# Interleaving the two output halves of each layer's matmuls in a five-layer recurrent tanh stack

**Profile.** How to read it: one execution, slowest core, us unless ns; L and a number is a source line. 1 busy time by engine, 2 the same in 40 slices (tenths; PEclk the granted TensorE clock), 3 DMA queues, 4 the chain that set the end, 5 groups by cost and what they waited for, 6 DMA issues and landing times.

```text
span 917.1 us, 12967 instructions
## 1 busy us (share of the span) xinstructions
PE 903.3 (98%) x4055; PEld 750.2 (82%) x4055; DVE 694.4 (76%) x720; ACT 691.1 (75%) x960; POOL 3.3 (0%) x84
## 2 busy tenths in 40 slices
PE   6999999999999999999999999999999999999997
PEld 5888888888888888888888888888888888888886
DVE  3688777787786877778687787777778678777785
ACT  5378888877677888877776888887767688888873
POOL 1000000000000000000000000000000000000000
PEclk9899999999999999999999999999999999999998
DMA  3000000000000000000000000000000000000000
GB/s 124 1 1 1 0 0 0 0 24 1 0 1 13 0 0 0 0 0 23 0 0 0 11 0 0 0 0 0 0 0 0 11 0 0 0 0 0 0 0 12
DMA packets 6327, 5.11 MB, mean 6 GB/s; under 512 B 412, under 2 KB 6312, under 8 KB 6312
## 3 DMA queue, kind: packets, MB, share of 16 engines
q1 hardware_dynamic: 6144, 4.92, 1.7%
q10 hardware_dynamic: 168, 0.01, 0.0%
HBM read 3.88 MB, written 1.05 MB: 5 GB/s over the span
## 4 chain that ended last, share of the span: by engine, by line
PE 98%; DVE 1%; DMA 1%; ACT 0%; issue 0%; SPq 0%
PE ps L169 95%; PE ps L346 1%; PE ps L252 1%; DMA x_rows<-in_r_x_dram 1%; PE ps L264 1%; ACT tgt L479 0%; PE ps L297 0%; DVE g L650 0%; DVE t_lo L619 0%; PE ps L237 0%; ACT u_sb L417 0%; DVE h_hi L654 0%; PE ps L303 0%; DVE h_lo L656 0%; DVE t_hi L617 0%
## 5 line engine op out<-in xcount | busy, mean ns | idle before, releaser
L169 PE MATMUL ps<-t_lo,w_hi 128*128 128x512 f32 x1264 | 493.6, 391 | 0.2 <-DVE t_lo L554 0.2
L169 PE MATMUL ps<-t_hi,w_hi 128*128 128x512 f32 x1264 | 492.4, 390 | 0.0
L169 PE MATMUL ps<-t_hi,w_lo 128*128 128x512 f32 x1264 | 492.3, 389 | 0.0
L479 ACT ACTIVATE tgt<-ps,bias,down_tab 128x512 f32<-128x512 f32 x372 | 282.4, 776 | 84.8 <-PE ps L169 84.7
L619 DVE SCALAR_TENSOR_TENSOR t_lo<-tgt,up_tab,t_hi 128x1024 fp32r<-128x1024 f32 x186 | 238.9, 1284 | 112.0 <-ACT t_hi L489 107.7
L169 PEld LDWEIGHTS ps<-t_hi,w_lo 128*128 128x128 f32 x1264 | 237.6, 188 | 50.0
L169 PEld LDWEIGHTS ps<-t_hi,w_hi 128*128 128x128 f32 x1264 | 237.7, 188 | 49.4
L169 PEld LDWEIGHTS ps<-t_lo,w_hi 128*128 128x128 f32 x1264 | 237.7, 188 | 49.4 <-DVE t_lo L554 0.6
L479 ACT ACTIVATE tgt<-ps,bias 128x512 f32<-128x512 f32 x254 | 173.1, 687 | 99.5 <-PE ps L169 99.3
L619 DVE SCALAR_TENSOR_TENSOR t_lo<-tgt,t_hi 128x1024 fp32r<-128x1024 f32 x126 | 154.4, 1225 | 66.7 <-ACT t_hi L489 63.3
L479 ACT ACTIVATE tgt<-u_sb,bias,ramp_tab 128x512 f32<-128x512 f32 x124 | 93.7, 805 | 0.1
(11 more groups left out here) (58 smaller groups left out, 158.3 us busy)
## 6 DMA issues: line engine op xcount, KB each, us to landing
x_rows<-in_r_x_dram SPq DMA_DIRECT2D x4, 512.0 KB, 3.5
w_rows<-in_L_rec_Ws_dram SPq DMA_DIRECT2D x5, 256.0 KB, 6.3
out_dram<-y_sb SPq DMA_DIRECT2D x4, 256.0 KB, 2.2
w_in_rows<-in_L_rec_W_in_dram SPq DMA_DIRECT2D x1, 256.0 KB, 4.5
head_rows<-in_L_rec_W_head_dram SPq DMA_DIRECT2D x1, 128.0 KB, 5.9
b_head_all<-in_L_rec_b_head_dram SPq DMA_DIRECT2D x1, 64.0 KB, 5.1
w_scale<-in_L_rec_scales_dram ACTq DMA_DIRECT2D x1, 2.5 KB, 4.2
bias_rows<-in_L_rec_b_in_dram ACTq DMA_DIRECT2D x1, 1.0 KB
```

The costliest lines, as they stand in the source:

```text
L169: last = nc.tensor.matmul(out, w[:, k, cols], v[:, k, :], start=(start and k == 0 and i == 0), stop=(k == HB - 1 and i == len(ops) - 1), s ...
L479: nc.scalar.activation(tgt[l][:, parity, o, :], source, ACT.Tanh, bias=bias[:, 1 + l, o:o + 1], scale=scale).then_inc(tanh_done[l], 1)
```

**Timings so far.**

| | us | share of the span |
|---|---|---|
| median of 3 runs (918.52 to 918.81) | 918.78 | |
| span of the profiled execution | 917.1 | |
| TensorE matmul busy (4055 instructions) | 903.3 | 98% |
| TensorE weight load busy (4055) | 750.2 | 82% |
| VectorE busy (720) | 694.4 | 76% |
| ScalarE busy (960) | 691.1 | 75% |
| chain that ended last, TensorE's part | | 98%, line 169 alone 95% |

**Task.**

```python
B, IN, H, OUT, L = (1024, 256, 256, 128, 5)      # x has 2048 rows, steps = 30
x_emb = x @ W_in.T + b_in
Wsc = Ws * scales[:, None, None]
h0 = jnp.zeros((L, x.shape[0], H), x.dtype)
def step(h, _):
    pre = jnp.concatenate([x_emb[None], h[:-1]], axis=0)
    tgt = jnp.tanh(jnp.einsum('lbi,loi->lbo', pre, Wsc) + bs[:, None, :])
    h_new = (1.0 - ALPHA) * h + ALPHA * tgt      # ALPHA = 0.5
    return (h_new, None)
h_final, _ = jax.lax.scan(step, h0, None, length=steps)
return h_final[-1] @ W_head.T + b_head
```

**Modification.** In a layer the loop over the output halves moves innermost. Before: six passes for half 0, then six for half 1. After: each pair of weights part and moving tile is used for half 0 and at once for half 1, so that two passes in a row have the same moving operand, different weights and different PSUM banks. Both halves' `mm_done` come from the last two passes, and the wait for the old tanh of both halves stands ahead of the first pass. The products for t0, u and the head are as they were.

```diff
             def layer(l, c, w, first, parity):
                 n = wave_number(c, w)
                 pe.wait_ge(split_done[l - 1], n + 1)
-                for o in range(HB):
-                    if not (isinstance(n, int) and n == 0):
-                        pe.wait_ge(tanh_done[l], 2 * n + o - 1)
-                    passes(ps[:, Z_BANK[l] + o, :], w_hi[:, l], w_lo[:, l], t_hi[l - 1][:, parity],
-                           t_lo[l - 1][:, parity], o, first).then_inc(mm_done[l], 1)
+                if not (isinstance(n, int) and n == 0):
+                    pe.wait_ge(tanh_done[l], 2 * n)
+                hi, lo = t_hi[l - 1][:, parity], t_lo[l - 1][:, parity]
+                ops = [(w_hi, lo), (w_hi, hi), (w_lo, hi)]
+                for k in range(HB):
+                    for i, (weights, moving) in enumerate(ops):
+                        for o in range(HB):
+                            end = k == HB - 1 and i == len(ops) - 1
+                            last = nc.tensor.matmul(ps[:, Z_BANK[l] + o, :], weights[:, l, k, o * P:(o + 1) * P],
+                                                    moving[:, k, :], start=(first and k == 0 and i == 0), stop=end,
+                                                    skip_group_check=True)
+                            if end:
+                                last.then_inc(mm_done[l], 1)
```

**Effect.** New time over old: 1.0037, so close to no change.

The changed kernel takes 922.19 us (median of 6 runs, 921.56 to 922.22), the kernel before 918.73 us in the same comparison (918.52 to 918.81). The ratio is 1.0037, 95% interval 1.0024 to 1.0049: 3.46 us more. The profiled execution of the changed kernel took 922.03 us, with a span of 920.2 us.

What follows compares the result with a forecast made beforehand. TensorE was taken to bound the kernel (98% of the span). Terms 0.46, 1.1 and 0.9 us summed to +2.5 us, plus 0.5 us for chunk seams: 918.8 + 3.0 = 921.8 us, range 917.5 to 925.5.

Steps and rivals of the forecast that it cites:

- two terms that were too large: The 0.9 us for the run's start and the 0.5 us for the chunk seams.
- The spacing stays: TensorE's steady part: passes stay 0.2268 us apart, since the old order already holds each kind of step.
- The way to a faster kernel: All 3,744 passes: alternating banks saves 0.005 us each, 19 us, giving about 900 us; faster by over 0.2%: chance 0.12.
- Steady rounds hide the later handover: Layer 1's t_lo to layer 2's product: some 2.6 us free, under 1 us asked, so no cost.
- The chunk seams: Seams between chunks, with no idle TensorE before: an estimated 0.5 us more.
- The start, 0.9 us: Start of the run: shared columns wait twice for a layer's whole chain, 2 x 0.46 = 0.9 us.
- The final product's start, 0.46 us: End of the run: TensorE starts on t_lo without slack, so the later second tanh adds 0.46 us.
- From the last pass to the head, 1.1 us: Last layer: first half reaches tanh, VectorE and head 1.13 us later; VectorE's steps end about that much later, 1.1 us.

**Why the prediction was right.**

The forecast was 3.0 us slower, 921.8 us, and 922.19 us was measured. The direction and its mechanism, a later handover that shows only where the pipeline is thin, held. That the sum came out so near is in part luck: two terms that were too large (1.4 us together) met two that were too small (1.5 us together).

The main cause of the measured outcome is the later handover at the end of the run. Both halves of a product now end together, so the two tanh that follow run one behind the other instead of the first under the second half's passes. At the end nothing hides this: the final product, the last of layer 4, started 1.17 us later behind the product before it, and the head another 1.13 us later behind the final product. The other part of the loss is that the head, now later, ran wholly at the lower clock. With the last three products put back into the old order, the other 3,708 interleaved passes left as they are, the kernel took 918.72 us against 918.73 of the kernel before.

- **The spacing stays: right.** The forecast read from the old order that same moving tile, new weights and a change of bank cost nothing, for all of these already occurred in it at the same 0.227 us. The 3,914 steps from start to start between 30.7 and 904.4 us take 873.68 us before and 873.67 us after. The way to a faster kernel, 19 us off by alternating banks, gave nothing; its price of 0.005 us a pass was a guess behind which stood no row.
- **Steady rounds hide the later handover: right.** The forecast counted 2.6 us free between layer 1's t_lo and layer 2's product, with under 1 us asked. It was 2.35 us, as that product started at 407.75 and not at about 408.0; with the change 1.91 us are left. The chunk seams, for which 0.5 us were allowed, cost nothing measurable.
- **The start, 0.9 us: wrong.** The forecast had the products of single columns wait for a layer's whole chain. They wait for `col_g`, a short chain of the columns' own, and follow directly behind a layer's passes, at 31.40 and 38.68 us before and at 31.51 and 38.79 after. What does take a layer's chain there, layer 3's first product, had 0.78 us to spare, of which the change took 0.37. At the last pass ahead of the final product the changed kernel stood 0.10 us behind. It did so already at 16.96 us against 16.84, before the first pass that the change touches, so this is no part of the change.
- **The final product's start, 0.46 us: mis-sized, 1.17 measured.** The delay of t_lo itself is 905.23 - 904.76 = 0.47 us, 0.37 without the 0.10 us by which that execution was behind, so about as forecast. The step that failed is what comes last there. Layer 4 has two products in a row at the end, and the change moved the wait for the old tanh of both halves ahead of the first pass; that tanh ends at 905.96. With only the final product in the old order, with a wait for each half, the gap had 0.59 us over the old one, and with the whole change 1.17.
- **From the last pass to the head, 1.1 us: right,** 2.85 - 1.72 = 1.13 us.
- **The clock, not in the forecast: 0.8 us.** TensorE idled 2.5 us ahead of the head (1.3 before), and the head began behind the point at which the clock fell to its lower level, 911.4 us. Its 24 passes took 4.97 us from first start to last, against 4.18. With the idle stretches filled with unused passes the clock stayed up, both took 3.07 us, and the kernels came to 920.24 and 918.13 us. By these medians 2.11 us of the loss are handover and 1.35 are the clock, by the traces 2.3 and 0.8; the filled kernels' times spread over 1.4 and 1.6 us, so the split is known no better than that.

The terms of the two traces: 0.10 + 1.17 + 1.13 + 0.79, less 0.04 within the final product, are 3.15 us, against 3.1 us between the spans. The medians differ by 3.46 us; where the other 0.3 us lie is not shown, as there is one trace of each kernel.

In these traces filled stretches kept the clock at 1.00, and idle ones were followed by 0.50. The Trainium skill says that the throttled state is the default and that activity releases it ("TensorE: Matmul & The Clock Gate", section "What's actually happening"), and that the point of the change varies from run to run. These traces agree with both, the second as the last section shows.

**What to carry to other kernels.**

In an order of passes, look first at what already stands side by side in the old one: if a change of bank or weights costs no more than a pass without it, alternating them gives nothing. Grouping that makes two results ready together delays the first one by nearly a whole group; it is free as long as the consumer has slack, and must be paid wherever the pipeline drains. If a kernel wants the grouping for other reasons, keep the old order for the last products, with one wait for each half: done for the last three, that brought this one back to the time before, and done for the last one alone, it brought 2.45 of 3.46 us back.

**What the runs showed of the hardware.**

**The point at which the clock rises near the start differs from run to run of the same work.** Windows from 30 to 32 us of the kernel before, of the changed kernel, and of the changed kernel with the three final products in the old order, which has the same instructions there as the changed one:

```profile
30.00:32.00 2.00, 2.00 (x13) 1.70 (x12) 0.85 (x1) 1.04 (x2) 0.00 (x0) 0.91 0.00 0
```

```profile
30.00:32.00 2.00, 2.00 (x12) 1.70 (x10) 0.75 (x1) 0.52 (x1) 0.00 (x0) 0.82 0.00 0
```

```profile
30.00:32.00 2.00, 2.00 (x6) 1.55 (x5) 0.78 (x1) 0.00 (x0) 0.00 (x0) 0.50 0.00 0
```

The third stood at half clock throughout and did half as many passes; from there on it was 0.8 us behind the kernel before. Its clock also fell later at the end, at 912.9 us and not 911.0, so that nearly all of its head ran at the upper level (3.23 us against 4.18) and the total came out the same. In all four kernels without filling passes the clock fell 880.6 us behind its rise (it rose at 30.37, 30.72, 31.67 and 32.25 us and fell at 911.01, 911.36, 912.31 and 912.89), though TensorE idled for different times ahead of the fall; the filling passes moved the fall to 918.7 us in the changed kernel and to 917.0 in the kernel before. In the two filled kernels the end no longer pays a late rise back, and their times spread over 1.4 and 1.6 us against at most 0.7 us of the others. That the spread comes from this is argued from one trace of each, not shown.

**Alternating PSUM banks on each pass did not disturb the clock.** The page of the changed kernel has it at 90% or more in each of the 40 slices of the run but the second and the last, and from 30.7 to 911.4 us the trace shows no fall. The Trainium skill tells of a kernel that cycled through banks, idled between groups and lost throughput to a clock going up and down ("TensorE: Matmul & The Clock Gate", section "A second HAM failure mode: psum-queue depth-cycling"). Here TensorE did not idle between groups, and nothing of the kind shows.

**The spacing of passes is 226.8 ns for 512 columns,** each under new weights, in either order. The same page of the Trainium skill gives, in its section "Back-to-back issue gap", about 216 ns for an isolated gap at 512 columns and about 131 ns for a sustained stream of weight loads and matmuls. This stream shows neither; the measurement decides here, and no run of this case tells where the difference comes from.
